# First head pair of queries and keys written by TensorE into its stack rows, four chunks for the other heads, one pass for the first stage of two layers, five score banks in the last stages

### What does this kernel compute?

```python
...
def _attention(h, W_qkv, b_qkv, W_proj, b_proj):      # H = 16 heads of 18
    b, l, c = h.shape
    qkv = h @ W_qkv + b_qkv
    qkv = qkv.reshape(b, l, 3, H, D)
    q, k, v = (qkv[:, :, 0], qkv[:, :, 1], qkv[:, :, 2])
    scale = D ** (-0.5)
    scores = jnp.einsum('blhd,bmhd->bhlm', q * scale, k)
    attn = jax.nn.softmax(scores, axis=-1)
    o = jnp.einsum('bhlm,bmhd->blhd', attn, v).reshape(b, l, c)
    return o @ W_proj + b_proj
ada = jax.nn.silu(c) @ W_ada + b_ada
shift_msa, scale_msa, gate_msa, shift_mlp, scale_mlp, gate_mlp = jnp.split(ada, 6, axis=-1)
h = _modulate(_layernorm(x), shift_msa, scale_msa)
x = x + gate_msa * _attention(h, W_qkv, b_qkv, W_proj, b_proj)
h = _modulate(_layernorm(x), shift_mlp, scale_mlp)
mlp = jax.nn.gelu(h @ W_fc1 + b_fc1, approximate=True) @ W_fc2 + b_fc2
x = x + gate_mlp * mlp
```

### What was edited?

- The queries and keys of heads 0 and 1 are no longer in a chunk. The weights of these heads are laid out three times side by side (by eight copies on ScalarE for each layer), so that one product of seven matmuls gives all 118 rows of the pair's lanes at once; ScalarE copies the result into the stack, and VectorE subtracts in place in the 18 rows of each lane that hold the low part. No DMA takes part in it. There are four such products in layers 0 and 1 (queries and keys, two halves each) and three in layer 3.
- The other 14 heads make four chunks of 126 rows instead of five. One chunk's load (two in layer 3) is issued ahead of the first pass, and each other one behind the maxima rows of a pass. The order of the rows in the stack is high, high, low for queries and low, high, high for keys.
- In layers 0 and 1 the first stage is one pass with four units in a turn, like the others. All its 16 maxima, the split, and 6 maxima of the next stage (2 before) stand ahead of it, put between the chunk and value products.
- The maxima ahead of the first pass take banks 4 and 5 or 6 and 7 in turn, and the value tiles banks 0 to 3. The last pass of a layer turns over five score banks instead of three.

```diff
@@ -48,9 +48,10 @@
 DX = D + 2 * REST
 XROWS = 3 * REST + 2
 QK = 2 * D
-NM = 5
+NM = 4
 M_HEADS = 7
-M_ROWS = [126, 126, 126, 126, 72]
+M_ROWS = [126] * NM
+PAIR_COLUMN = sum(M_ROWS)
 FC = FF // P
 TERMS = 3 * HD
 LOW = 64
@@ -95,8 +96,7 @@
         return []
     if l == LAST:
         return [(s, (0, 2, 1, 3), 0, OWN) for s in range(STAGES[l])]
-    first = [(0, (0, 2), 0, HT), (0, (1, 3), HT, TT)]
-    return first + [(s, (0, 2, 1, 3), 0, TT) for s in range(1, STAGES[l])]
+    return [(s, (0, 2, 1, 3), 0, TT) for s in range(STAGES[l])]
 PASSES = [passes(l) for l in range(L)]
@@ -116,10 +116,8 @@
 def chunk_slots(l):
     if l == LAST:
-        q, k = [(0, h) for h in range(NH)], [(1, h) for h in range(NH)]
-        n = 2 * M_HEADS
-        return q[:n] + k[:n] + q[n:] + k[n:]
-    return [(w, h + j) for h in range(0, NH, 2) for w in range(2) for j in range(2)]
+        return [(w, h) for w in range(2) for h in range(2, NH)]
+    return [(w, h + j) for h in range(2, NH, 2) for w in range(2) for j in range(2)]
 def chunk_blocks(l, e):
@@ -139,8 +137,11 @@
 ROW_BLOCKS = [[] if l == CROSS else [chunk_blocks(l, e) for e in range(NM)] for l in range(L)]
-HIGH_ROWS, LOW_ROWS = ((0, HD), (0, 2 * HD)), ((2 * HD,), (HD,))
-FIRST_LOADS = [3] * LAST + [4]
+HIGH_ROWS, LOW_ROWS = ((0, HD), (HD, 2 * HD)), ((2 * HD,), (0,))
+FIRST_LOADS = [[0]] * LAST + [[0, 2]]
+LATER_LOADS = [[[1], [2], [3]]] * LAST + [[[1, 3]]]
+
+PAIR_LOW = (32, 0)
 SECOND = FC // 2
...
@@ -199,13 +197,13 @@
         return [], [], []
     stream = [[("max", p, i) for i in range(n)] for p, n in enumerate(MAX_UNITS[l])]
-    spare = 4 if l == LAST else 2
+    spare = 4 if l == LAST else 6
     first = stream[0] + [("split", 0)] + stream[1][:spare]
     left, turns, due = sum(stream[1:], [])[spare:], [], None
     full = MAX_UNITS[l][-1] // TT
     for p, (stage, _, _, _) in enumerate(PASSES[l]):
         for kc in range(TT):
-            n = 1 if p == 0 and kc in FIRST_SINGLE else full
+            n = full
             items, split = left[:n], due
             due = None
             for item in items:
...
@@ -258,12 +257,26 @@
 def value_bank(t):
-    return (0, 1, 2, 7)[t % 4]
-
-
-def qk_pair(e):
-
-    return (3, 0, 1, 2, 3)[e]
+    return t % 4
+
+
+def aux_bank(l, n):
+
+    if n < len(PLANS[l][0]):
+        return 4 if n % 2 else 6
+    return 5 if n % 2 == 0 or n > AUX[l].index(("split", len(PASSES[l]) - 1)) else 3
+
+
+def score_bank(l, u):
+
+    last = COUNTS["unit"][l] - TT * PASS_UNITS[l][-1]
+    return u % 3 if u < last else (u - last) % 5
+
+
+def bank_user(l, u):
+
+    same = [v for v in range(max(0, u - 5), u) if score_bank(l, v) == score_bank(l, u)]
+    return same[-1] if same else None
 def c_pair(e):
...
@@ -592,10 +648,6 @@
                 if l >= 1:
                     sp.wait_ge(fc2_ready, before("tiles", l))
-                for j in range(2):
-                    sp.dma_start(k_stack[lane_rows(j, 2, TERMS)].bitcast(F32).rearrange("r h (a t) -> r (h a) t", t=P),
-                                 ones2[0:2].bitcast(F32).unsqueeze(1).broadcast_to([2, PAIRS * TT, P])).then_inc(rows_loaded, 16)
-
                 def load_chunk(e):
                     for done, tile, firsts in ((high_parts_done, high[e], HIGH_ROWS), (low_parts_done, low[e], LOW_ROWS)):
@@ -607,7 +659,11 @@
                                 sp.dma_start(stack[lane_rows(parity, HD, first), pair:pair + n, 0:cols].bitcast(F32),
                                              tile[r0:r0 + HD * n, 0:cols].bitcast(F32)).then_inc(stack_loaded[e], 16)
-                for e in range(FIRST_LOADS[l]):
+                sp.wait_ge(pair_high_done, before("pairs", l) + 3)
+                for j in range(2):
+                    sp.dma_start(k_stack[lane_rows(j, 2, TERMS)].bitcast(F32).rearrange("r h (a t) -> r (h a) t", t=P),
+                                 ones2[0:2].bitcast(F32).unsqueeze(1).broadcast_to([2, PAIRS * TT, P])).then_inc(rows_loaded, 16)
+                for e in FIRST_LOADS[l]:
                     load_chunk(e)
                 for p, (s, _, t0, t1) in enumerate(PASSES[l]):
@@ -619,8 +675,9 @@
                             row = queries[lane_rows(parity, 1, TERMS + j), s * pairs:(s + 1) * pairs, t0 * P:t1 * P]
                             sp.dma_start(row.bitcast(F32).rearrange("p h (a t) -> p (h a) t", t=P),
                                          neg_parts[parity * m:(parity + 1) * m, p % 2, j].bitcast(F32)).then_inc(neg_rows_loaded, 16)
-                    if FIRST_LOADS[l] + p < NM:
-                        load_chunk(FIRST_LOADS[l] + p)
+                    if p < len(LATER_LOADS[l]):
+                        for e in LATER_LOADS[l][p]:
+                            load_chunk(e)
                 sp.wait_ge(pv_done, before("turn", l + 1))
                 if l + 1 < L:
@@ -828,6 +885,18 @@
                 act.wait_ge(wq_chain, 7 * l + 4)
                 nc.scalar.copy(wq_x[3 * REST:3 * REST + 1], raw_x[3 * REST:3 * REST + 1]).then_inc(wq_chain, 1)
+            def repeat_weights(l):
+
+                if l == CROSS:
+                    return
+                act.wait_ge(wq_chain, 7 * l + 7)
+                for dst, src in ((wt_hi, wq_hi), (wt_lo, wq_lo)):
+                    for i in range(2):
+                        nc.scalar.copy(by_terms(dst[:, i]), three_times(src[:, i])).then_inc(wt_ready, 1)
+                    nc.scalar.copy(fill(dst[:]), fill_of(src[:])).then_inc(wt_ready, 1)
+                nc.scalar.copy(by_terms(wt_x[0:XROWS]), three_times(wq_x[0:XROWS])).then_inc(wt_ready, 1)
+                nc.scalar.copy(fill(wt_x[0:XROWS].unsqueeze(1)), fill_of(wq_x[0:XROWS].unsqueeze(1))).then_inc(wt_ready, 1)
+
             def copy_mods(l, i=0):
                 c0, c1 = mod_pieces(l)[i]
                 act.wait_ge(ada_ready, mod_count(l, i))
@@ -879,21 +948,40 @@
                         nc.scalar.copy(at_hi[:, b0:b0 + 4].rearrange("p b n -> p (b n)"), ps[:, 7]).then_inc(c_back_hi, 1)
             high_parts(0, 0, 0, HALF)
+            repeat_weights(0)
             copy_mods(0, 1)
             for l in range(L):
                 width, tiles = WIDTH[l], HALF_TILES[l]
+                def pair_high(i):
+
+                    what, n, bank, cols = pair_banks(l)[i]
+                    act.wait_ge(pair_ready, before("pairs", l) + i + 1)
+                    nc.scalar.copy(pair_stack(l, what)[0:LOW + TERMS, 0, n * HALF:n * HALF + cols], ps[0:LOW + TERMS, bank, 0:cols]).then_inc(pair_high_done, 1)
+
+                if l != CROSS:
+                    pair_high(0)
                 high_parts(l, 0, 1, HALF)
-                def chunk_high():
+                def chunk_high(e):
+                    act.wait_ge(qk_ready, before("parts", l) + e + 1)
+                    nc.scalar.copy(split_chunk(l, high[e], e), chunk_banks(l, e)).then_inc(high_parts_done, 1)
+
+                def queries_and_keys():
                     if l == 0:
                         act.wait_ge(rows_stored, 16)
-                    for e in range(NM):
-                        rows, cols, bank = M_ROWS[e], chunk_columns(l, e), 2 * qk_pair(e)
-                        act.wait_ge(qk_ready, before("parts", l) + e + 1)
-                        src = ps[0:rows, bank:bank + 2].rearrange("p n t -> p (n t)")[:, 0:cols]
-                        nc.scalar.copy(high[e][0:rows, 0:cols], src).then_inc(high_parts_done, 1)
+                    if l == LAST:
+                        chunk_high(0)
+                        chunk_high(1)
+                    pair_high(1)
+                    pair_high(2)
+                    if l < LAST:
+                        chunk_high(0)
+                        pair_high(3)
+                        chunk_high(1)
+                    chunk_high(2)
+                    chunk_high(3)
                 def copy_values():
                     for t in range(TT):
...
@@ -1163,16 +1251,40 @@
                 first = before("parts", l)
                 if l == CROSS:
                     cross_attention()
-                for e in range(NM if l != CROSS else 0):
-                    rows, cols, bank = M_ROWS[e], chunk_columns(l, e), 2 * qk_pair(e)
+                def pair_low(i):
+
+                    what, h, bank, cols = pair_banks(l)[i]
+                    dve.wait_ge(pair_high_done, before("pairs", l) + i + 1)
+                    for lane in range(0, P, LOW):
+                        rows = slice(lane + PAIR_LOW[what], lane + PAIR_LOW[what] + HD)
+                        terms = pair_stack(l, what)[rows, 0, h * HALF:h * HALF + cols]
+                        ins = nc.vector.tensor_tensor(terms, ps[rows, bank, 0:cols], terms.bitcast(F32), ALU.subtract)
+                    ins.then_inc(pair_low_done, 1)
+
+                def chunk_low(e):
                     dve.wait_ge(high_parts_done, first + e + 1)
-                    nc.vector.tensor_tensor(low[e][0:rows, 0:cols], ps[0:rows, bank:bank + 2].rearrange("p n t -> p (n t)")[:, 0:cols],
```

(183 more changed lines are left out.)

17 lines of the change are left out of this document (13 added, 4 removed).

### What does the profiler show before the change?

One profiled execution on the slowest core, in us unless ns is written; L12 is line 12 of the kernel. 1 busy time (PEld: TensorE's weight loads), 2 busy tenths in 40 slices (PEclk: granted clock), 3 DMA queues, 4 the chain that ended last, 5 costly groups with the idle time before them and its releaser, 6 DMA issues.

```text
span 1049.6 us, 14798 instructions; the slowest of 8 cores (1025.5 to 1049.6 us)
## 1 busy us (share of the span) xinstructions
PE 913.7 (87%) x5883; PEld 570.7 (54%) x5883; DVE 654.9 (62%) x1075; ACT 492.2 (47%) x894; POOL 207.1 (20%) x210
## 2 busy tenths in 40 slices
PE   2846999999878998899999979999889899948877
PEld 1633333333266885433333337988777778835346
DVE  6433899998076574799999518365444655727713
ACT  2202368877724322348777763351125144213733
POOL 2125700000002030670000000000479000306600
PEclk9866999999998998999999998888769999978958
DMA  6265200000060014620000015300623300143100
GB/s 179 77 151 133 69 2 1 3 1 2 1 180 0 1 50 122 163 71 2 2 2 2 2 42 130 30 1 1 134 82 97 93 30 1 57 116 97 37 1 12
DMA packets 21968, 57.14 MB, mean 54 GB/s; under 512 B 4854, under 2 KB 10116, under 8 KB 21899
## 3 DMA queue, kind: packets, MB, share of 16 engines
q1 hardware_dynamic: 16747, 40.76, 15.7%
q0 software_dynamic: 5152, 15.44, 5.4%
HBM read 32.96 MB, written 0.34 MB: 32 GB/s over the span
## 4 chain that ended last, share of the span: by engine, by line
PE 68%; DVE 13%; DMA 7%; SPq 6%; ACT 3%; issue 2%; DVEq 0%; ACTq 0%
PE ps L1339 17%; PE ps L1582 13%; PE ps L1567 11%; PE ps L1537 8%; DVE maxima L1183 5%; SPq L607 3%; PE ps L1675 3%; PE ps L1677 3%; PE ps L1676 3%; DMA q_stack<-neg_parts 2%; PE ps L1325 2%; DMA k_stack<-low 2%; SPq L620 2%; PE ps L1453 2%; ACT prob L936 1%
## 5 line engine op out<-in xcount | busy, mean ns | idle before, releaser
L1183 DVE TENSOR_REDUCE maxima<-ps 128x2 f32<-128x1024 f32 x288 | 341.0, 1221 | 96.4 <-PE ps L1537 92.9
L936 ACT ACTIVATE prob<-ps 128x512 f32<-128x512 f32 x576 | 303.1, 601 | 155.1 <-PE ps L1567 152.8
L1582 PE MATMUL ps<-prob,V 128*32 128x512 f32 (+1 forms) x1280 | 179.1, 577 | 0.4 <-ACT o_T L925 0.3
L1567 PE MATMUL ps<-q_stack,k_stack 56*128 56x512 f32 x512 | 151.4, 474 | 20.9 <-DMA q_stack<-neg_parts 10.4
L1567 PEld LDWEIGHTS ps<-q_stack,k_stack 56*128 56x128 f32 x512 | 66.3, 185 | 152.2 <-ACT prob L936 111.4
L1537 PE MATMUL ps<-k_stack,q_stack 54*128 54x512 f32 x608 | 118.8, 448 | 22.7 <-DMA k_stack<-low 17.2
L1537 PEld LDWEIGHTS ps<-k_stack,q_stack 54*128 54x128 f32 x608 | 57.8, 191 | 65.3 <-DVE maxima L1183 29.6
L955 ACT ACTIVATE hid<-ps 128x512 f32<-128x512 f32 (+1 forms) x63 | 35.7, 567 | 94.5 <-PE ps L1339 85.2
L1675 PE MATMUL ps<-w_hi,hid_hi 128*128 128x288 f32 x234 | 73.0, 312 | 0.0
L1676 PE MATMUL ps<-w_hi,hid_lo 128*128 128x288 f32 x234 | 70.6, 302 | 0.0
L1677 PE MATMUL ps<-w_lo,hid_hi 128*128 128x288 f32 x234 | 70.6, 302 | 0.0
(11 more groups left out here) (168 smaller groups left out, 1459.5 us busy)
## 6 DMA issues: line engine op xcount, KB each, us to landing
ada_tile<-ada_w SPq DMA_DIRECT2D x3, 1944.0 KB
raw<-w_fc POOLq DMA_DIRECT2D x12, 432.0 KB, 4.4
raw<-w_fc POOLq DMA_DIRECT2D x12, 384.0 KB, 4.7
raw<-w_qkv SPq DMA_DIRECT2D x8, 432.0 KB, 9.8
q_stack<-high SPq DMA_DIRECT2D x24, 144.0 KB
k_stack<-high SPq DMA_DIRECT2D x24, 144.0 KB
mods<-mods_scratch SPq DMA_DIRECT2D x3, 864.0 KB, 4.5
raw<-w_fc_x POOLq DMA_DIRECT2D x8, 220.5 KB, 4.4
```

Source lines behind the costliest of these rows:

```text
L936: nc.scalar.activation(prob[:, turn % 2, k], ps[:, u % 3], ACT.Exp, scale=ATTN_SCALE).then_inc(exp_done, 1)
L1183: nc.vector.reduce_max(dst, ps[:, bank:bank + 2], AX_X).then_inc(aux_free, 1)
L1567: ins = nc.tensor.matmul(ps[:, u % 3, j * width:(j + 1) * width], k_of(head, SROWS, slice(kc * P, (kc + 1) * P)), q_of(l, head, SROWS, col ...
L1582: ins = nc.tensor.matmul(ps[TILE_HEADS * j:TILE_HEADS * (j + 1), 7, 0:width], V[:, kc, head * VW:head * VW + TILE_HEADS], prob[:, turn % 2 ...
```

### How fast was the old version?

| | before |
|---|---|
| median of 3 runs | 1051.16 us |
| profiled execution, its own time | 1051.43 us |
| its span in the profile (slowest core, core 2) | 1049.6 us |
| spans of the 8 cores | 1025.5 to 1049.6 us |
| granted TensorE clock of core 2, mean | 0.902 |
| busy: PE / DVE / ACT / POOL | 87% / 62% / 47% / 20% |
| chain that ended last | PE 68%, DVE 13%, DMA 7%, SPq 6%, ACT 3%, issue 2% |

### What was predicted before the run?

Bound by DMA-queue waits at the fronts of layers 0, 1 and 3, and by VectorE's maxima and short turns in the first stages of layers 0 and 1. 38 + 12 - 5 + 9 = 54 us gives 997; plus 6 for stalls, 1003 us, range 984 to 1028.

### Faster or slower?

The kernel now needs 4.1% less time.

The changed kernel takes 1006.74 us (median of 4 runs, 1003.8 to 1011.34), against 1050.08 us for the kernel before (4 runs). The ratio is 0.959, with a 95% interval of 0.9536 to 0.9643: 43 us faster. In some executions the cores of one die run at a lower granted clock and take some per cent longer, whatever the kernel; such executions are left out of every ratio.

The account below looks back on a forecast made before the run.

Parts of the forecast that it names:

- first stages: Layers 0 and 1: run as an ordinary pass of about 22 us instead of 43 and 39, saving 38 us in all.
- front of layer 0: Before layer 0's first pass: maximum 20 us earlier, 12 added maxima cost 15, maxima rows 7 less; net 12 us earlier.
- front of layer 1: Before layer 1's first pass: maximum about 10 us earlier, outweighed by 15 us of added maxima and pair copies; 5 us later.
- layer 3: Half of the first eight maxima run before the loads, with fewer issues ahead of these; 9 us less, an estimate.
- stalls: Dense chains at the fronts with two buffers of maxima, and chunks 1 to 3 landing late for later stages; 6 us reserved.
- five score banks: Expected, together with the added ScalarE copies, to about cancel; no gain or loss counted.
- The danger that the forecast named: Layers 0 and 1: late loads, TensorE at low clock in the fronts, losses above savings; about 1065 us; over 1% slower 0.03.
- late loads: Loads put behind the passes arrive after the maxima that need them; part of the path to about 1065 us.

### Why the forecast held, and which of its terms did not

The forecast was 54 us from four terms (first stages, front of layer 0, front of layer 1, layer 3), lowered to 47 for stalls (1003 us, 984 to 1028); 43 were measured, 1006.7 us. The term for the first stages was right and those for the two fronts had the right sign. Layer 3 was forecast to gain 9 us and lost 12 to 16, and the five score banks were put at nothing and gave 9 to 12. That the sum still came within 4 us is in part luck, since these two errors, the reserve of 6 us for stalls and a clock that no term spoke of offset each other.

**The main cause.** TensorE writes the first head pair into its stack rows, so the maxima of that pair need no load, and the time that was a wait for the DMA queue now holds maxima between the products. Then the first stage can be one pass, and the last stage has more score banks. Measured by undoing parts: with pair, four chunks and five score banks but the first stage still in two passes the kernel took 1018.7 us, about 30 less than the kernel before (1049.1 beside it). In its profile the first scores came 18.6 us earlier in layer 0 and 4.7 in layer 1 (medians of the eight cores). The one pass on top of the rest is worth 12 us: the first stages gain 33 us and the fronts take back 24, by the same medians. With all but the five score banks the kernel took 1018.6 us, against 1006.6 beside it: the banks give 12 of the 43 us. The pair with its four chunks is left with about 19 by difference. No run separates in it the pair from the shorter queue, in which one chunk's loads instead of three stand ahead of the maxima rows; these rows took 11.14 us to land on core 2 of the kernel before and 3.79 on core 5, and are no longer a wait of the chain in layers 0 and 1.

**The first stage as one pass: right.** The forecast read an ordinary stage as 22 us and the first as 43 and 39, and took 38 us for both layers. From the first scores to the first turned output it went from 51.7 to 28.6 us in layer 0 and from 45.6 to 29.0 in layer 1 on core 2: 23 and 17, 40 us in all. Over the eight cores the medians give 18.7 and 16.8, 35.5 in all.

**The fronts of layers 0 and 1: right way round, each some 4 to 6 us too good.** Forecast were first scores 12 us earlier in layer 0 and 5 us later in layer 1. On core 2 they came 6.6 us earlier and, from the same point of the layer, 9.1 later. The first maximum was forecast at 43 us and came at 46; that execution also began its first product 4.8 us later, at 29.9 instead of 25.1 us, and without that layer 0 had gained 11.4. This start is scatter and not the change (28.7 and 28.8 us as medians of the eight cores). The 12 us were read from core 2 alone, where the maxima rows took 11.14 us to land in layer 0; on four others (cores 3 to 6) they took 3.8 to 6.6, and from the first product to the first scores the median core gained only 6.3 us. In layer 1 the keep-awake matmuls (of a constant with itself, whose result nothing reads) stand on the chain where a DMA wait stood before (2.81 us), so by the chain they are now a cost by themselves; no run left them out:

```profile
398.57 4.54 DVE maxima L1295 x4
...
403.95 4.56 PE ps L1424 x20
408.51 0.72 PE ps L1724
```

Four maxima and the twenty matmuls stand between the split and the first scores. That the front is no free place for maxima is shown by the kernel before with only the one pass put in, which took 1038.5 us: ten maxima in a row took 11.42 us there, and of 34 us that the two stages gained the fronts took back 23 (medians of the cores). This is why one pass was worth about 10 us by itself, and not 38. The danger that the forecast named, a fall of TensorE to the low clock in the fronts, was not made worse by the change: from the first product to the first scores of layer 0 core 2 had a granted clock of 0.76 before (25 to 93 us) and 0.91 after (30 to 86 us), and in layer 1's front 0.84 (391 to 433 us) and 0.87 (358 to 409 us).

**Layer 3: wrong, and the step that failed outright.** The forecast was 9 us less, from half of the first maxima running ahead of the loads. The first scores moved little (from the transposes of the second half of H 49.8 us before and 49.6 after on core 2, 52.4 and 48.2 on the median core), and the layer as a whole then came out longer up to its last maxima rows: 16 us on core 2, 12 on the median core. Two things had been passed over. The loads of the last two chunks had been put behind the maxima rows of the first pass, twelve issues from 901.8 to 913.4 us, the last of them landing at 924.9; VectorE stood 14.19 us ahead of the first maximum of the third stage, and TensorE stood 13.83 us for the same load. The queue had stood still for 19 us just ahead. With these loads moved there, nothing else changed, the kernel took 994.1 us instead of 1006.7, and the wait was gone. The forecast had named late loads as a danger and left 6 us for them in all; it had not counted when each load would be issued in layer 3, where a pass is only some 12 us long. Second, the rows of ones can be loaded only behind the first pair's copy now, since that copy writes over them; they stand ahead of the chunk loads, and four issues took 7.06 us behind them and 3.35 us where they had gone ahead. With most of the rows of ones put ahead again, layer 3 was 4 us shorter by the traces (97.2 to 93.2 us on the median core), about what the early maxima had won there; the times of the runs scatter too much to show it.

**The five score banks: wrong.** They were held to cancel against the added ScalarE copies, without a row for either. They saved 4.4 us at the end of each of the two layers by the traces, 8.8 in both, and 12 us by the times. The last stage has no maxima. ScalarE was busy 5.8 of 8 us there and TensorE 6.8 of 8 in the kernel before, a sign that neither bounds and that the buffers between them do, and with five banks both were busy 8.0 of 8. The eight copies stand in a stretch of ScalarE that nobody waited for (28.3 to 30.2 us in layer 0, with its next work at 37.1).

**What was not in the forecast: the clock of the slowest core.** Of the 40 us between the two profiled spans of core 2, 9 come between the projections of layers 1 and 2, where the program is the same. The kernel before, then the changed one, over that stretch on core 2:

```profile
626.00:745.00 119.00, 116.67 (x610) 101.35 (x611) 67.88 (x180) 39.36 (x65) 9.24 (x13) 0.81 0.29 57
```

```profile
580.00:688.00 108.00, 102.93 (x609) 88.10 (x610) 68.01 (x181) 38.93 (x65) 9.45 (x13) 1.00 0.30 62
```

The granted clock was 0.81, between the two levels of 1.2 and 2.4 GHz, and 1.00 after. It is not tied to the program: core 5 of the kernel before had 0.98 in the same execution there, and between its profiled spans lie 32 us (1035.4 and 1003.2). Over the runs of the comparison on one chip the median core went from 1039.3 to 999.5 us and the slowest from 1047.1 to 1005.5, so that the change is worth about 40 us on the median core and 2 more on the slowest. What sets the 0.81 off on one core and not on another stays open.

### What carries over to other kernels?

Where a stage waits for a reshuffle through the DMA queue, let TensorE write the first operands where they are needed, and put the work that stood behind the wait into the gap; without such a gap, the one pass kept only 10 of the 34 us that it gained in the stages, as the added work ahead of it took the rest. When loads are put off, write down for each when it is issued and when it is first read, stage by stage: one list of twelve issues in the wrong place took 12.6 us. Size a wait on the median core and not on the slowest alone. A stretch in which two engines that pass buffers to each other are both busy 70 to 85% can be short of buffers: here more banks were worth 12 us.

### What did the runs show of the hardware?

The granted clock of 0.81 held on core 2 from 640 to 740 us of the kernel before, and on core 3 with it, while core 0 of the same die had 1.00:

```profile
640.00:740.00 100.00, 98.34 (x503) 84.87 (x496) 55.58 (x143) 35.47 (x58) 6.81 (x10) 0.81 0.17 30
```

```profile
640.00:740.00 100.00, 93.57 (x518) 79.28 (x516) 55.71 (x142) 38.17 (x63) 9.26 (x13) 1.00 0.25 44
```

Twenty-eight matmuls of the MLP's first product took 7.35 or 7.62 us in this stretch and 6.45 in the same stage of the changed kernel, at a granted clock of 1.00. The Trainium skill, "TensorE: Matmul & The Clock Gate", Part 1, tells of a peak-current limit that takes the whole die to 13/16 of the clock, 81.2%, when three cores of it run dense matmuls. The level agrees with the 0.81 here; that it takes the whole die does not, as two of the four cores kept 0.98 and 0.97 over layer 1's projection and MLP, and the measurement decides.

In the kernel before with only the one pass put in, one core of eight (core 4) fell to a granted clock of 0.50 in the last stage of layer 0, after a stretch at 1.00 in which PE was busy 6.64 of 8 us, and stayed there for about 30 us while PE was busy 7.0 to 7.5 of 8:

```profile
252.00:260.00 8.00, 6.64 (x39) 2.09 (x39) 0.56 (x2) 6.26 (x13) 0.00 (x0) 1.00 0.01 3
260.00:268.00 8.00, 7.20 (x26) 1.85 (x25) 0.00 (x0) 4.56 (x9) 0.00 (x0) 0.57 0.00 0
268.00:276.00 8.00, 7.48 (x28) 2.32 (x26) 0.78 (x3) 4.15 (x8) 0.00 (x0) 0.50 0.01 2
```

The core began its projection of layer 0 at 299.1 us, core 2 at 285.7, though both had turned their first output within 1.2 us of each other; it ended as the slowest. Such gaps do not bring it about as a rule: the changed kernel with three score banks has them too, and over six runs its slowest core stood 5.3 us above the median core, against 6.0 with five.
